# A recommendation tower: one-hot compares over table pairs, and SyncE fetching one feature of six tiles instead of five

**Profiler page.** The page is one execution under the profiler, slowest core; times in us unless marked ns, Lnnn a source line. Parts: engine busy times, 40 slices in busy tenths (PEclk is TensorE's granted clock), DMA queues, the critical chain, the costliest instruction groups (busy, mean ns, idle before and its releaser), DMA issues. The chain is left out here.

```text
span 388.6 us, 9370 instructions
## 1 busy us (share of the span) xinstructions
PE 364.7 (94%) x2924; PEld 348.1 (90%) x2924; DVE 211.0 (54%) x792; ACT 241.0 (62%) x713; POOL 275.8 (71%) x290
## 2 busy tenths in 40 slices
PE   3988989799999999999998999989999998999987
PEld 1978979699899999999897999979999997999885
DVE  7897566614756456453666346463564543840344
ACT  5546678545766676665765566656667666567562
POOL 5777777777777777777777777777777777777400
PEclk9999999989999999999999999999999999999999
DMA  8954612222131322213213132122314214111100
GB/s 228 264 147 110 179 55 84 57 74 71 51 89 52 89 57 63 76 51 67 79 51 91 55 83 58 57 84 55 86 55 89 57 51 94 56 48 57 41 2 1
DMA packets 23434, 30.24 MB, mean 78 GB/s; under 512 B 12722, under 2 KB 16378, under 8 KB 23385
## 3 DMA queue, kind: packets, MB, share of 16 engines
q0 software_dynamic: 9056, 18.56, 18.6%
q1 hardware_dynamic: 14329, 11.09, 10.3%
HBM read 29.59 MB, written 0.05 MB: 76 GB/s over the span
## 5 line engine op out<-in xcount | busy, mean ns | idle before, releaser
L403 POOL DMA_INDIRECT rows<-in_tbl,gather_ids x283 | 275.0, 972 | 88.6 <-issue 86.0
L731 ACT ACTIVATE gram_sb<-gramp 27x104 f32<-27x104 f32 x488 | 121.6, 249 | 72.5 <-PE gramp L523 67.3
L908 DVE TENSOR_SCALAR onehot<-ids_all 125x256 fp32r<-125x256 f16 x512 | 130.2, 315 | 62.9 <-PE lookp L453 58.4
L523 PE MATMUL gramp<-features 128*123 128x104 f32 x992 | 122.7, 269 | 3.3 <-ACT features L731 1.8
L523 PEld LDWEIGHTS gramp<-features 128*123 128x123 f32 x992 | 116.3, 187 | 5.4 <-issue 5.1
L453 PE MATMUL lookp<-onehot,table_hi 125*128 125x256 f32 x512 | 78.9, 295 | 2.7 <-DVE onehot L908 2.7
L453 PE MATMUL lookp<-onehot,table_lo 125*128 125x256 f32 x512 | 75.6, 291 | 0.0
L453 PEld LDWEIGHTS lookp<-onehot,table_hi 125*128 125x128 f32 x512 | 66.9, 193 | 5.8 <-DVE onehot L908 5.1
L453 PEld LDWEIGHTS lookp<-onehot,table_lo 125*128 125x128 f32 x512 | 66.0, 192 | 0.0
L919 DVE STREAM_TRANSPOSE gram_sb<-gram_sb 128x832 f32<-128x832 f32 (+2 forms) x18 | 17.1, 948 | 61.7 <-issue 44.0
L731 ACT ACTIVATE features<-fillp 128x512 f32<-128x512 f32 (+1 forms) x64 | 34.7, 547 | 8.7 <-PE fillp L494 8.2
(11 more groups left out here) (86 smaller groups left out, 247.8 us busy)
## 6 DMA issues: line engine op xcount, KB each, us to landing
rows_by_row<-in_tbl SPq DMA_DIRECT2D x640, 0.5 KB
rows<-in_tbl,gather_ids POOLq DMA_INDIRECT x283, 2.5
ids_all<-ids_dram SPq DMA_DIRECT2D x8, 250.0 KB
features<-in_tbl SPq DMA_DIRECT2D x4, 448.0 KB
ids_all<-ids_dram SPq DMA_DIRECT2D x12, 125.0 KB
rows<-in_r_dense_x SPq DMA_DIRECT2D x16, 64.0 KB, 4.2
rows<-in_tbl SPq DMA_DIRECT2D x2, 448.0 KB
w_sb<-in_W_top SPq DMA_DIRECT2D x1, 512.0 KB, 5.0
```

Of the source, the lines that this page charges most:

```text
L403: pool.indirect_dma_start(rows[:, t, SLOTS.index(f), :], None, tables[f], bass.IndirectOffsetOnAxis(ap=gather_ids[:, s * 2 + t, f:f + 1], ...
L523: last = pe.matmul(bank[0:GW, q * 4 * GC:(q + 1) * 4 * GC], quad.rearrange("d j f -> d (j f)")[:, 0:GW], quad[:, :, 0:GC], start=True, sto ...
L731: return act.activation(o, i, ACT.Copy)
L908: last = dve.tensor_scalar(onehot[:, k % HOTS, c, :], ids_all[0:RP, g, j, :], float(c), None, ALU.is_equal)
```

**Starting point.**

| | before |
|---|---|
| time, median of 3 | 391.38 us (389.79 to 392.91) |
| the profiled execution: its time / its span | 390.72 us / 388.6 us |
| busy: TensorE / GpSimd / ScalarE / VectorE | 94% / 71% / 62% / 54% |
| compares on VectorE | 512, busy 130.2 us |
| gathers on GpSimd | 283, busy 275.0 us |
| by-row transfers on SyncE | 640 |

**Computes.**

```python
# 2048 samples, 26 tables of 128 columns (8 of them with 1000 rows), ids: 2048 x 26
e = jnp.stack([tbl_0[ids[:, 0]], ..., tbl_25[ids[:, 25]]], axis=1)       # 2048 x 26 x 128
c = jnp.concatenate([e, r_dense_x[:, None, :]], axis=1)                  # 2048 x 27 x 128
z = jnp.einsum('bfd,bgd->bfg', c, c)[:, TRIU_I, TRIU_J]                  # 351 pairs per sample
h = jnp.concatenate([z, r_dense_x], axis=1)                              # 2048 x 479
h = jnp.maximum(h @ W_top1 + b_top1, 0.0)                                # 512
h = jnp.maximum(h @ W_top2 + b_top2, 0.0)                                # 256
y = h @ W_top3
```

**Modification.** The compares go over both tables of a pair at once: one instruction writes 2 x 256 columns of one chunk, and a one-hot buffer holds four chunks of two tables where it held eight chunks of one. Lookups go by half (four chunks of both tables) accordingly. In the first series the first two builds come ahead of the first split, table 0 is copied back by TensorE like the others, ScalarE drains the numbers of pair g one table earlier, and its copies of the looked-up rows come one table later. SyncE issues the first layer's weights ahead of the first spread, two by-row batches between the first two spreads, and feature 9 of six tiles in all, the last of them (7, 1).

```diff
-    BY_ROW, BY_ROW_TILES = 9, [(2, 0), (3, 0), (4, 1), (5, 1), (7, 0)]
-    BATCHES = [3, 3, 4] * 4 + [0, 0]
+    BY_ROW, BY_ROW_TILES = 9, [(1, 1), (3, 0), (4, 0), (5, 1), (6, 1), (7, 1)]
+    FIRST_BATCHES, BATCHES = 2, [3, 2, 4, 3, 3, 4, 3, 3, 4, 3, 3, 4, 3, 4]
...
-        onehot = sb("onehot", [RP, HOTS, CH, SB], f32r)
+        onehot = sb("onehot", [RP, HOTS, 2, CH // 2, SB], f32r)
...
-            spread_ids(1, 0)
             sp.wait_ge(w1z_zeroed, 2)
             for c, at, row, n in W1Z_RUNS:
                 sp.dma_start(w1z_raw[c][at:at + n, :], w1[row:row + n, :]).then_inc(w1z_loaded, 16)
+            spread_ids(1, 0)
...
+            for batch in itertools.islice(batches, FIRST_BATCHES):
+                load_rows(batch)
             spread_ids(1, 1)
             sp.dma_start(w1d[:, :], w1[PAIRS:PAIRS + D, :]).then_inc(weights_loaded, 16)
...
-            def lookup_part(s, k, n):
+            def lookup_part(s, i, n):
+                g, h, j = i // 2, i % 2, n // 2
...
-                table = (table_hi, table_lo)[half]
-                for c in range(c0, c0 + CH // 2):
-                    last = pe.matmul(lookp[g % 2][:, j * SB:(j + 1) * SB], table[:, k, c, :], onehot[:, k % HOTS, c, :],
-                                     start=(half == 0 and c == 0), stop=(half == 1 and c == CH - 1))
+                table = (table_hi, table_lo)[n % 2]
+                for c in range(CH // 2):
+                    last = pe.matmul(lookp[g % 2][:, j * SB:(j + 1) * SB], table[:, 2 * g + j, h * CH // 2 + c, :],
+                                     onehot[:, i % HOTS, j, c, :], start=(h == 0 and n == 0 and c == 0),
+                                     stop=(h == 1 and n % 2 == 1 and c == CH // 2 - 1), skip_group_check=True)
...
-                for c in range(CH):
-                    last = dve.tensor_scalar(onehot[:, k % HOTS, c, :], ids_all[0:RP, g, j, :],
-                                             float(c), None, ALU.is_equal)
-                    if c == CH // 2 - 1:
-
-                        last.then_inc(onehot_half, 1)
-                        dve.wait_ge(onehot_half, s * NO + k + 1)
+                for c in range(CH // 2):
+                    last = dve.tensor_scalar(onehot[:, i % HOTS, :, c, :], ids_all[0:RP, g, :, :],
+                                             float(h * CH // 2 + c), None, ALU.is_equal)
                 last.then_inc(onehot_built, 1)
...
+            build(0, 0)
+            build(0, 1)
+            split(0)
             dve.wait_ge(ids_transposed, 1)
             zero_pads(0)
-            for k in range(NO):
+            split(1)
+            zero_pads(1)
+            for k in range(2, NO):
                 split(k)
                 build(0, k)
```

More of the change, by code:

```diff
@@ L86, in dlrm_tower @@
     HALF = NO // 2
-    assert AT[NL // 2] == HALF
+    assert AT[NL // 2] == HALF and all(len(x) == 2 for x in LOOKUPS)
     RING = 3
@@ L237, in dlrm_tower @@
         pads_zeroed = [sem(f"pads_zeroed{i}") for i in range(RING)]
-        onehot_half = sem("onehot_half")
         onehot_built = sem("onehot_built")
@@ L365, in load_rows @@
                                  by_row_bytes[bass.ds(place, ROW_BYTES)].unsqueeze(0)).then_inc(rows_by_row_loaded[n % 2], 16)
+            sp.wait_ge(w1z_zeroed, 2)
+            for c, at, row, n in W1Z_RUNS:
+                sp.dma_start(w1z_raw[c][at:at + n, :], w1[row:row + n, :]).then_inc(w1z_loaded, 16)
+            spread_ids(1, 0)
             batches = iter(range(len(BY_ROW_TILES) * (P // ROW_BATCH)))
@@ L369, in _ @@
             sp.wait_ge(row_ids_ready, 1)
+            for batch in itertools.islice(batches, FIRST_BATCHES):
+                load_rows(batch)
+            spread_ids(1, 1)
+            sp.dma_start(w1d[:, :], w1[PAIRS:PAIRS + D, :]).then_inc(weights_loaded, 16)
+            sp.dma_start(w2_sb[:, :, :], w2.rearrange("(c p) n -> p c n", p=P)).then_inc(weights_loaded, 16)
+            sp.dma_start(w3_rows[:, :], bass.AP(w3.tensor, w3.offset, [[0, P], [1, N2]])).then_inc(weights_loaded, 16)
+            sp.dma_start(b1_sb[:, :], b1.rearrange("(c p) -> p c", p=P),
+                         allow_slow_non_contiguous=True).then_inc(weights_loaded, 16)
+            sp.dma_start(b2_rows[:, :], bass.AP(b2.tensor, b2.offset, [[0, P], [1, N2]])).then_inc(weights_loaded, 16)
             for s in range(1, SUPER):
@@ L434, in ids_fill @@
                 last.then_inc(bank_filled[bank], 1)
-            def lookup_part(s, k, n):
-                g = max(x for x in range(NL) if AT[x] <= k)
-                j = k - AT[g]
-                half, c0 = n // 2, n % 2 * (CH // 2)
+            def lookup_part(s, i, n):
+                g, h, j = i // 2, i % 2, n // 2
                 first = s == 0
                 if n == 0:
[L442 to L445, removed]
+                    pe.wait_ge(onehot_built, s * NO + i + 1)
+                    if h == 0 and not (first and g < 2):
                         pe.wait_ge(lookup_drained, s * NL + g - 1)
[L447 to L450, removed]
-                table = (table_hi, table_lo)[half]
-                for c in range(c0, c0 + CH // 2):
-                    last = pe.matmul(lookp[g % 2][:, j * SB:(j + 1) * SB], table[:, k, c, :], onehot[:, k % HOTS, c, :],
-                                     start=(half == 0 and c == 0), stop=(half == 1 and c == CH - 1))
+                if first:
+                    pe.wait_ge((hi_ready, lo_ready)[n % 2], 2 * g + j + 1)
+                table = (table_hi, table_lo)[n % 2]
[3 more added lines that the diff above has]
+                                     stop=(h == 1 and n % 2 == 1 and c == CH // 2 - 1), skip_group_check=True)
                 if n == 3:
@@ L460, in copy_high @@
                 pe.wait_ge(hi_ready, k + 1)
-                pe.wait_ge(lo_ready, k)
-                if k == 1:
+                if k == 0:
                     pe.wait_ge(ident_r_made, 1)
                     pe.wait_ge(row_ids_ready, 1)
+                else:
+                    pe.wait_ge(lo_ready, k)
                 for h in range(2):
@@ L469, in copy_high, with first_lookup @@
                 last.then_inc(hi_copied, 1)
-            def first_lookup(k):
-                if k + 1 < NO:
-                    copy_high(k + 1)
+            def first_lookup(i):
+                if i >= 2 and i + 1 < NO:
+                    copy_high(i + 1)
                 for n in range(4):
-                    lookup_part(0, k, n)
+                    if i == 0 and n % 2 == 1:
+                        copy_high(n // 2 + 1)
+                    lookup_part(0, i, n)
             def rows_fill(s, t, g):
@@ L707, in _ @@
             pe.wait_ge(ident_made, 1)
-            for g in range(NL):
+            for g in range(NL - 1):
                 ids_fill(0, 0, g)
-            for k in range(NO - 2):
-                first_lookup(k)
+            copy_high(0)
+            ids_fill(0, 0, NL - 1)
+            for i in range(NO - 2):
+                first_lookup(i)
             for g in range(3):
@@ L860, in _ @@
                  idsp.rearrange("k (t j q) -> k t j q", j=4, q=QUADS)).then_inc(ids_ready, 1)
+            drain_ids(0, 0)
             for k in range(NO):
@@ L864, in _ @@
                 copy(table_hi[:, k], table_raw[k]).then_inc(hi_ready, 1)
-                if k in AT:
-                    drain_ids(0, AT.index(k))
                 if k == 0:
@@ L869, in _ @@
                                    scale=float(ROW_BYTES)).then_inc(row_ids_ready, 1)
-                if k in (3, 5):
-                    drain_lookup(0, 0, k // 2 - 1)
+                if k < NL - 1:
+                    drain_ids(0, k + 1)
+                if k in (4, 6):
+                    drain_lookup(0, 0, k // 2 - 2)
             drain_lookup(0, 0, NL - 2)
@@ L886, in _, with build @@
         def _(dve):
-            def build(s, k):
-                g = max(x for x in range(NL) if AT[x] <= k)
-                j = k - AT[g]
+            def build(s, i):
+                g, h = i // 2, i % 2
                 if s == 0:
-                    if j == 0:
+                    if h == 0:
                         wait_drained(dve, 0, ("ids", g))
-                elif k % HALF == 0:
-                    dve.wait_ge(ids_spread[k // HALF], spreads_until(s) * 16)
-                    numbers = ids_half_of(k // HALF).rearrange("p k c -> p (k c)")
+                elif i % HALF == 0:
+                    dve.wait_ge(ids_spread[i // HALF], spreads_until(s) * 16)
+                    numbers = ids_half_of(i // HALF).rearrange("p k c -> p (k c)")
                     dve.tensor_scalar(numbers, numbers, minus_row[0:RP, :], None, ALU.add).then_inc(ids_shifted, 1)
[L901 to L905, removed]
+                    dve.wait_ge(ids_shifted, (s - 1) * 2 + i // HALF + 1)
+                if i >= HOTS:
+                    dve.wait_ge(looked_up, s * NO + i - HOTS + 1)
+                elif i == 0 and s > 0:
                     dve.wait_ge(looked_up, s * NO)
```

(24 more changed lines are left out.)

**Effect.** Run time went up by 2.7%.

The change made the kernel slower: 402.35 us (median of 4, 401.37 to 402.84) against 391.79 us, a ratio of 1.0271 with a 95% interval of 1.0222 to 1.032.

What follows compares the result with a forecast made beforehand. SyncE's full transfer queue was taken to decide: tile (7, 1)'s rows, at 370 us, come late for TensorE and add 1 to 2 us, taken as 1.0, to an end 20.3 us later: 392.4 us, range 389.0 to 394.4.

Steps and rivals of the forecast that it cites:

- SyncE decides: SyncE's issue queue sets the end: seven batches behind its last spread bring tile (7, 1)'s rows at 370 us.
- the 1 to 2 us foretold: At TensorE's last group with feature 9: rows arriving at 370, TensorE ready at 366 to 367; 1.0 us taken.
- the first layer's weights (11.19 us) fit into SyncE's stretch before 22.12: Early in SyncE's queue: moving the weights there frees 11.19 us, so its tile loop starts about 3 us later than 43.17.
- the wait for the compares behind it, which was to go: TensorE's wait at 329.40 us, behind SyncE's last spread: most of it goes, with that spread at 319.0 us.
- The rest of the sum: At the kernel's end: the late row's delay is added onto an end 20.3 us behind TensorE's last feature 9 group.
- The way to the other side: Strongest rival, early SyncE: 3 us sooner than counted, rows in time, 389.3 us; no chance of its own given.
- GpSimd's end moves 1.3 us forward: GpSimd's back-to-back gathers, one per 1.28 us: six by-row tiles take one gather off, ending them 1.3 us sooner.
- the compares count for little: VectorE's compares write as many elements as before, so little time was counted for them.
- what the first series gains is absorbed by the gathers: First series, early in the kernel: any gain vanishes where TensorE later waits for gathers; no size given.

**Why the prediction was wrong.**

The main cause of the loss is the sixth tile whose feature 9 SyncE fetches row by row: eight more batches of 16 transfers in a SyncE that had no room for them, so that the last rows, and the last spread of sample numbers, came late. Without that tile, and with all else of the change kept, the kernel took 393.93 us instead of 402.35. SyncE's new program alone, put on the kernel before, took 401.83; the compares over pairs and the reordered first series alone took 393.48, where the kernel before took 391.5 to 392.4 in its series of runs.

The prediction was 392.4 us, from 389.0 to 394.4. Point by point:

- **That SyncE decides: right.** It said that SyncE issues without a pause from 22 us to its last spread, that seven batches now stand behind that spread, and that the rows of the last tile, (7, 1), would arrive late and push an end that follows 20.3 us later. TensorE did wait for that row (2.08 us, and 4.64 us with the first spread put back ahead of the weights), and the end came 20.1 us after it. That 2.08 us looks like the 1 to 2 us foretold is chance: TensorE itself reached the group at 377.84, 9.6 us later than before.
- **The step that failed: that the first layer's weights (11.19 us) fit into SyncE's stretch before 22.12 and free as much, so that its loop starts about 3 us later.** It started 14.7 us later (57.87 against 43.17). The two early batches took 15.4 us with their start, and nothing came off for the weights, which went out behind the wait and took 10.20 us. The stretch was not free: SyncE stood in it waiting for its store of the sample numbers, issued at 9.39 and seen done only at 24.59, while the tables loaded. The trace before showed this too: it charged 11.2 us to the compares and the last 1.3 us, up to 22.12, to the store, and the prediction read only the first. (The store was seen done between 22.1 and 25.3 us over the profiles in which SyncE stood waiting for it, so some 2.5 of the 14.7 us are its spread.) With the weights issued ahead of that wait they took 18.88 us instead of 10.20 to issue, the loop started only 4.3 us sooner, and the kernel still took 399.81 us. Less than half of the room counted on was there.
- **What hung on it.** The last spread came at 330.23, not 319.0; so the wait for the compares behind it, which was to go, was 3.92 us long. The last row was used at 380.41, where 370 was predicted; TensorE's group with feature 9 of the last tile started at 368.25 before. The rest of the sum held: 388.6 us of span before and the 12.2 us from 368.25 to 380.41 make 400.8, and the span was 400.5. The start of the loop was mis-sized by 11.7 us, close to the 11.19 us that the weights were to free and did not, and the time was off by 10.
- **The way to the other side pointed wrong.** The prediction's strongest rival had SyncE come through its early part 3 us sooner than counted; it came 12 us later. No rival asked what else the wait in that stretch was for.
- **That GpSimd's end moves 1.3 us forward, with one gather fewer: wrong.** Its last gather started 3.3 us later. In the five kernels with the compares over pairs, 67 to 71 gathers took 1.045 us or more and the last one started at 367.6 to 368.9; with the old compares it was 8 and, under SyncE's new program, 12, and the last one started at 364.3 and 364.7.
- **That the compares count for little: right for the time, not for VectorE.** They went from 130.2 to 94.9 us of busy time. With the gathers slower, the kernel that had the new compares and SyncE's program of before stood at 1.0017 (0.9984 to 1.005) of before.
- **That what the first series gains is absorbed by the gathers: not shown by itself**, as no run had the reordered series alone. A loss there was absorbed: a wait of 5.8 us near 40 us, in the kernel with five tiles, left the time at 1.0039 (1.0003 to 1.0075).

The loss has two ways to the end, the late last spread and the late rows, and one was seen alone. With the weights ahead of the wait for the store, the lookups behind the last spread did not wait for compares, TensorE reached the last group at 371.84 and waited 3.34 us for the row, and the kernel still took 399.81 us. In the changed kernel the lookups waited 3.92 us and TensorE reached the group only at 377.84, so there most of the delay had come before the wait for the row: the two overlap and do not add up. What stays open is what the late last spread would cost with the rows in time, and whether the 0.4% left with five tiles is all the slower gathers.

**What to carry to other kernels.**

A queue that issues transfers one after another has a busy time of its own, though the profile's page does not count issuing as busy: add up its issues before you give it more, and check the last thing it must deliver against when that is used. An empty stretch in such a queue is room only if what it waits for is known, and if the transfers put there can move; ask for every wait of the program that stands in it, not only for the longest one that the trace charged. Here a delay early in the kernel was made good where the gathers set the pace, while a late row behind the last gather moved the end with it.

**What the runs showed of the hardware.**

- A store of 36 KB, issued at 9.39 us behind some 4 MB of table loads from the same engine, was seen done 15.2 us later: its own 72 packets of 512 bytes started only from 22.10 us on, and the last packets of the tables at 23.54. In the first 20 us the DMA share was 0.95. With 28 loads issued right behind the store, these took 18.88 us to issue instead of 10.20. The Trainium skill's "DMA: Bandwidth & Descriptors", section "Queues, rings and completion order", says that on each DMA engine descriptors are consumed in ring order; by that a small store stands behind the loads in front of it, and the trace agrees, with 12.7 us from the issue to its first packet.
- By busy time over count, one compare over 512 columns took 0.371 us of VectorE where two over 256 took 0.509: the second 256 columns added 0.117 us. GpSimd paid: with 283 gathers in both, the last started at 368.9 us instead of 364.3, and of the 71 slow gathers 68 overlapped in time with a compare. The Trainium skill's "SBUF — State Buffer", section "SBUF: two separate sides", calls the port pair that VectorE, in its two-port modes, shares with GpSimd an exclusive lock, held for the whole instruction by whichever started first. If the compares run in such a mode, longer ones would hold a gather longer, and the counts of slow gathers (8 against 71) fit that; no run shows the mode, and none took the lock away.
- After TensorE had stood idle for 6.1 us, its granted clock was 0.74 from 40 to 60 us, a mix of the 1.2 and 2.4 GHz levels: eight products of samples took 1.82 us where they take 1.00 later. Such a wait cost little at the end: 1.0039 of before with five tiles. Behind the waits for the last rows the low clock did cost time. From the late row to the end it was 20.1 us where TensorE had waited 2.08 us and the clock stayed at 1.00 from 370 to 390 us; 21.2 us behind a wait of 4.64 us (0.83 from 370 to 380 us, then 1.00); 22.3 us behind 4.13 us (0.80, then 0.85); and 22.4 us behind 3.34 us (0.73, then 0.93).
